# Attention output formed transposed, from 64-key pieces of the values, with probabilities divided before they are turned

## The chip, the cores and the metric

One core of a Trainium2 chip runs the whole program. The metric is device time in microseconds; smaller is better. TensorE is PE, VectorE is DVE, ScalarE is ACT, GpSimd is POOL, and SyncE is SP, which here only issues transfers.

## The reference

Three residual layers follow each other on x, 16 batches of 64 tokens by 512, in float32: cross attention to 512 keys, self attention with 16 heads of 32 and relative position terms, and a soft mixture of 16 experts. The change touches the second.

```python
def _L0_attn_ref(hidden_states, Wq, bq, Wk, bk, Wv, bv, Wo, bo, rel_emb, ...):
    q, k, v = shape_heads(hidden_states @ Wq + bq), ...
    scores = jnp.einsum('bhsd,bhkd->bhsk', q, k) / jnp.sqrt(jnp.float32(hd * scale_factor))
    ...
    scores = scores + c2p / bias_scale
    scores = scores + p2c.swapaxes(-1, -2) / bias_scale
    probs = jax.nn.softmax(scores.astype(jnp.float32), axis=-1).astype(q.dtype)
    ctx = jnp.einsum('bhsk,bhkd->bhsd', probs, v)
    ctx = ctx.swapaxes(1, 2).reshape(B, S, D)
    return ctx @ Wo + bo
...
x = x + _L0_xattn_ref(_layernorm(x, axis=-1), ctx_1024, mask_BxS2_bk0, ...)
x = x + _L0_attn_ref(_layernorm(x, axis=-1), ...)
x = x + _L0_ffn_ref(_layernorm(x, axis=-1), ...)
return x
```

## The kernel before

The program runs in phases, each a block that all engines enter together: `phase_queries` and `phase_context` (cross attention), `phase_projections` and `phase_attention` (self attention), `phase_norms` and `phase_routing_and_experts` (experts). Within a phase each engine runs its own list in order, and semaphores order them against each other. The 1,024 tokens are T = 8 tiles of P = 128 tokens, two batches of 64 each.

`phase_projections` leaves queries and keys by heads in `QTh` and `KTh`, and the values in `XT` (128 tokens of a tile by 512 in four chunks of 128 columns, tokens on partitions; `XT` is called `V` in `phase_attention`). Its SP list (L740 to L762) stores the products of relative positions to `scr_c2p` and `scr_p2c`, loads the first NREL = 3 tiles back (`load_relative`, two transfers to `c2p` and four to `p2c` a tile) and waits for the last stores.

`phase_attention` does, for each tile t:

- POOL copies the tile's queries to `q_of` (L1079). PE makes the scores of 16 heads in 64 small matmuls (L1105) and adds the turned `p2c` with eight transposes (L1110). The scores need four banks, and there is one set of them, so `scores(t+1)` waits until DVE has read those of t (`sc_ready`).
- DVE adds `c2p` while it reads the banks into `sc` (L1164) and takes the maximum (L1171); POOL subtracts it in place (L1089); ACT takes the exponential into `pr` (L1199); DVE sums it (L1187) and takes the reciprocal (L1189).
- PE turns `pr` in eight transposes (L1120), ACT evacuates them in two halves to `prT` (L1222). ACT has copied the values to `v_bd`, in blocks with zeros between so that a contraction over 128 partitions keeps two heads apart (L1208). PE multiplies (L1135, 32 matmuls, 64 columns out of one and 64 values wide), tokens on partitions, in `o_bank`.
- DVE multiplies `o_bank` with the reciprocals into `hatt` (L1178). PE turns that in four transposes (L118), ACT copies it to `AT` (L1229), which `phase_norms` multiplies with Wo.

The order on each engine is written out. PE's loop at t is `scores(t)`, `turn_probs(t-2)`, `turn_attended(t-3)`, `attend(t-2)`. DVE's is add and maximum of t, scaling of t-2, sum and reciprocal of t-1. POOL's is the queries of t+1, the subtraction of t. ACT's is the value copies and, behind the evacuation of t-2, the exponential of t-1, then the `AT` copy of t-3. `sc`, `pr`, `prT`, `q_of` are double. SP loads Wo first, then the relative terms of tiles 3 to 7, each once DVE has read the tile three before, and then the first expert weights (4 MB, L1070).

## Time and profile before

| | us |
|---|---|
| median of 3 runs | 560.51 |
| lowest and highest | 559.08, 564.01 |
| the profiled execution | 563.65 |
| its span | 561.9 |
| busy: PE, DVE, ACT, POOL | 492.7, 285.1, 211.2, 174.8 |
| mean granted clock of TensorE | 0.939 |
| `phase_attention`, from its first transfer to its last copy | 309.18 to 363.21 |

Times within the trace are microseconds from the span's start. A busy PE is not a PE at its peak, since its ends are modelled. Idle time carries the name of what ended it. The granted clock is given as a share of 2.4 GHz; its two levels are 0.50 and 1.00.

### The profile page before, as it was taken

The page shows a single profiled execution, that of the slowest core. Times are in us where ns is not written, and L with a number is a line of the kernel's source. Part 1 is how long each engine was busy: PE and PEld are TensorE (multiplying, and loading weights), DVE is VectorE, ACT ScalarE, POOL GpSimd, SP SyncE. Part 2 cuts the span into 40 slices and gives each one's busy share as a digit, 9 for nine tenths or more (in the row PEclk, how much of TensorE's full clock was granted, in tenths as well). Part 3 has the DMA queues.
Part 4 walks back from the last instruction along what each step waited for, and adds up shares of the span by engine and source line. Part 5 has one row for each costly group of instructions (what it writes and reads, how often), then busy time and mean ns, then how long its engine had stood idle before and what let it go on. Part 6 is the DMA issues. An engine that isn't in the chain of part 4 may idle for free. (4 is left out here: it accounts for less than half of the span.)

```text
span 561.9 us, 9046 instructions
## 1 busy us (share of the span) xinstructions
PE 492.7 (88%) x3560; PEld 342.0 (61%) x3560; DVE 285.1 (51%) x519; ACT 211.2 (38%) x403; POOL 174.8 (31%) x159
## 2 busy tenths in 40 slices
PE   7799989999987999999995698697977995699997
PEld 3377765655544778777774587565854544583454
DVE  1774025434435883343551598688657860005555
ACT  0152133423334433243430386742244651223333
POOL 0003343112002355800000544167444320006773
PEclk9969999999996999999999598988997998699999
DMA  7980001543835000155567789020000005700111
GB/s 279 333 342 0 1 0 38 220 192 150 308 141 161 9 1 0 53 163 167 162 189 225 198 199 367 17 71 1 1 1 0 0 2 143 230 1 20 38 39 56
DMA packets 21993, 63.51 MB, mean 113 GB/s; under 512 B 2368, under 2 KB 3904, under 8 KB 19776
## 3 DMA queue, kind: packets, MB, share of 16 engines
q1 hardware_dynamic: 21952, 62.95, 34.0%
q8 instruction: 28, 0.46, 0.3%
q14 instruction: 13, 0.11, 0.1%
HBM read 50.35 MB, written 12.58 MB: 112 GB/s over the span
## 5 line engine op out<-in xcount | busy, mean ns | idle before, releaser
L1656 POOL TENSOR_TENSOR so_lo<-so,so_hi 128x512 fp32r<-128x512 f32 x28 | 35.2, 1288 | 61.8 <-ACT so_hi L1737 61.8
L1750 DVE TENSOR_TENSOR so<-bank,M 128x512 f32<-128x512 f32 x32 | 22.1, 692 | 54.1 <-PE bank L1694 50.6
L1682 PE MATMUL bank<-SI,WR 128*128 128x256 f32 x128 | 31.0, 407 | 11.6 <-ACT Hs L1731 10.6
L1682 PEld LDWEIGHTS bank<-SI,WR 128*128 128x128 f32 x128 | 26.2, 206 | 16.8 <-ACT Hs L1731 11.0
L1023 ACT ACTIVATE qp<-bank 128x320 f32<-128x320 f32 x32 | 22.3, 805 | 29.2 <-PE bank L884 29.2
L547 PEld LDWEIGHTS bank<-ident,ctx 128*128 128x128 f32 x256 | 27.8, 141 | 8.2 <-issue 7.0
L980 DVE COPY qp<-bank 128x320 f32<-128x320 f32 x32 | 22.0, 774 | 19.7 <-PE bank L884 19.7
L547 PE MATMUL bank<-ident,ctx 128*128 128x128 f32 x256 | 30.1, 275 | 1.6 <-PEq L268 0.9
L1737 ACT ACTIVATE so_hi<-so 128x512 fp32r<-128x512 f32 x32 | 20.2, 633 | 29.7 <-PE bank L1712 18.3
L1546 PE MATMUL bank<-d_bd,XN 128*128 128x512 f32 x64 | 30.5, 621 | 1.0 <-DVE SI L1602 1.0
L606 DVE COPY ctxT<-bank 128x512 f32<-128x512 f32 x32 | 22.0, 689 | 17.5 <-PE bank L547 17.2
L531 POOL TENSOR_SCALAR mask_bias<-mask 128x512 f32<-128x512 uint8 x8 | 11.9, 1489 | 59.1 <-DVE sm L612 45.2
L558 PE MATMUL bank<-ctxT,QT 128*64 128x512 f32 x128 | 29.2, 598 | 1.1 <-ACT ctxT L641 1.1
L575 PE MATMUL bank<-ctx,probT 128*64 128x512 f32 x128 | 28.9, 593 | 0.7 <-ACT probT L651 0.7
L1079 POOL COPY q_of<-QTh 128x256 f32<-128x256 f32 x16 | 5.9, 399 | 72.7 <-POOLq L738 72.7
L641 ACT ACTIVATE ctxT<-bank 128x512 f32<-128x512 f32 x32 | 19.0, 597 | 18.5 <-PE bank L547 18.5
L767 POOL TENSOR_TENSOR xA_lo<-AT,xA_hi 128x512 fp32r<-128x512 f32 x8 | 10.7, 1332 | 49.0 <-ACT xA_hi L985 49.0
L1089 POOL TENSOR_TENSOR sc<-sc,hsmax 128x1024 f32<-128x1024 f32 x8 | 15.2, 1902 | 24.5 <-DVE hsmax L1171 24.5
L1342 PE MATMUL bank<-MU,XNT 128*128 128x256 f32 x64 | 17.1, 414 | 6.4 <-ACT XNT L1393 4.0
L1164 DVE TENSOR_TENSOR sc<-bank,c2p 128x1024 f32<-128x1024 f32 x8 | 15.0, 1879 | 15.0 <-PE bank L1110 15.0
L612 DVE TENSOR_TENSOR sm<-bank,mask_bias 128x512 f32<-128x512 f32 x8 | 5.5, 691 | 33.6 <-PE bank L558 33.6
L1105 PE MATMUL bank<-KTh,q_of 32*64 32x64 f32 x512 | 9.1, 270 | 15.3 <-POOL q_of L1079 7.7
(243 smaller groups left out, 1134.4 us busy)
## 6 DMA issues: line engine op xcount, KB each, us to landing
ctx<-in_ctx SPq DMA_DIRECT2D x16, 1024.0 KB, 6.9
scr_c2p<-qp SPq DMA_DIRECT2D x8, 640.0 KB
scr_p2c<-qp SPq DMA_DIRECT2D x8, 640.0 KB
c2p<-scr_c2p SPq DMA_DIRECT2D x16, 256.0 KB, 4.0
p2c<-scr_p2c SPq DMA_DIRECT2D x32, 128.0 KB, 4.2
...
```

Of the source, the lines that this page charges most:

```text
L547: last = pe.transpose(turn_banks[i % 4][:, k * P:(k + 1) * P], ctx[t % 3][:, b, k, c * P:(c + 1) * P], ident[:, :])
L558: last = pe.matmul(s_bank[64 * b:64 * b + 64, :], QT[:, c, t * P + 64 * b:t * P + 64 * b + 64], ctxT[t % 2][:, b, c, :], start=(c == 0), s ...
L575: last = pe.matmul(o_bank[64 * b:64 * b + 64, :], probT[t % 2][:, k, 64 * b:64 * b + 64], ctx[t % 3][:, b, k, :], start=(k == 0), stop=(k ...
L606: dve.tensor_copy(ctxT[t % 2][:, i // NC, i % NC, :], turn_banks[i % 4][:, :]).then_inc(turned_read[0], 1)
L641: act.activation(ctxT[t % 2][:, i // NC, i % NC, :], turn_banks[i % 4][:, :], ACT.Copy).then_inc(turned_read[1], 1)
L980: read_positions(dve, n - LAG, 0, lambda o, i: dve.tensor_copy(o, i))
L1023: read_positions(act, n - LAG, 1, lambda o, i: act.activation(o, i, ACT.Copy))
L1546: pe.matmul(si_banks[c][:, :], XN[:, t, c * P:(c + 1) * P], d_bd[t % 2][:, :, :], start=True, stop=True).then_inc(si_done, 1)
L1656: eng.tensor_tensor(so_lo[n % NSO][:, :], so[n % NSO][:, :], so_hi[n % NSO][:, :].bitcast(F32), ALU.subtract).then_inc(ready, 1)
L1682: last = pe.matmul(bank[e % 4][:, 0:B * SL], W1[:, e, c, :], SI[:, c, e, :, :], start=(c == 0), stop=(c == NC - 1))
L1737: act.activation(so_hi[n % NSO][:, :], so[n % NSO][:, :], ACT.Copy).then_inc(so_hi_ready, 1)
L1750: dve.tensor_tensor(so[n % NSO][:, :], bank[g][:, :], b2x[:, g, :], ALU.add).then_inc(so_ready, 1)
```

## The change

PE now forms the output of a tile transposed, heads' columns on partitions, so that it goes to `AT` without a turn. For that the values are the weights of the matmul (64 keys by 32 columns of a head) and the turned probabilities stream. A contraction over 64 partitions replaces the one over 128 with zero blocks, so `v_bd`, its memsets and copies go. Where batch and head pair lie in different halves of the partitions, the values are read from `VX`, a copy of `XT` with the halves swapped, made by four transfers of 256 KB that SP issues at the end of `phase_projections`.

With tokens along the free dimension the reciprocals can't be applied behind the product; so POOL multiplies `pr` with them in place before it is turned, behind the subtraction of the next tile, and `turn_probs` waits for that (`scaled`). DVE's scaling, PE's `turn_attended` and `hatt` go. The query copies move from POOL to ACT. ACT's loop is now exponential of t-1, queries of t+1, evacuation of t-2 and, behind the attend of the same tile, its copy to `AT`. PE's loop is `scores(t)`, `turn_probs(t-2)`, `attend(t-2)`, and `attend` waits for the `AT` copy of the tile before.

```diff
@@ -163,6 +163,9 @@
             with bc:
                 XT = sbc("XT", [P, NC, TOK])
 
+                VX = sbc("VX", [P, 2, TOK])
+                vx_loaded = [sem(f"vx_loaded{u}") for u in range(2)]
+
...
@@ -758,6 +761,12 @@
                         sp.wait_ge(qp_stored[u], 16 * 3)
                 if n >= NQ - NREL:
                     load_relative(sp, n - NQ + NREL)
+            for half in range(2):
+                sp.wait_ge(v_ready, NI * (half + 1))
+                there = slice(512 * half, 512 * half + 512)
+                for x in range(2):
+                    sp.dma_start(VX[64 * x:64 * x + 64, :, there],
+                                 XT[64 - 64 * x:128 - 64 * x, 2 * x:2 * x + 2, there]).then_inc(vx_loaded[half], 16)
...
@@ -1023,25 +1032,21 @@
                     read_positions(act, n - LAG, 1, lambda o, i: act.activation(o, i, ACT.Copy))
 
 
-def phase_attention(nc, a, sem, retire, sb, over, banks, ident, transposes, V, QTh, KTh, c2p, p2c, AT,
+def phase_attention(nc, a, sem, retire, sb, over, banks, ident, V, VX, vx_loaded, QTh, KTh, c2p, p2c, AT,
                     rel_loaded, load_relative, Wo, W1, wo_loaded, w1_loaded):
 
 
-    v_bd = [sb(f"v_bd{u}", [P, 2, 8, 2, HD]) for u in range(2)]
     sc = [sb(f"sc{u}", [P, H, S]) for u in range(2)]
     pr = [sb(f"pr{u}", [P, H, S]) for u in range(2)]
     prT = [over(f"prT{u}", [P, 8, P], "hWv", u, F32) for u in range(2)]
     q_of = [sb(f"q_of{u}", [P, G, 2, S]) for u in range(2)]
-    att = [sb(f"hatt{u}", [P, D]) for u in range(2)]
     smax = [sb(f"hsmax{u}", [P, H]) for u in range(2)]
     ssum = [sb(f"hssum{u}", [P, H]) for u in range(2)]
     srec = [sb(f"hsrec{u}", [P, H]) for u in range(2)]
 
 
-    s_bank, p_banks, o_bank, at_bank = banks[:, 0:4, :], (banks[:, 4, :], banks[:, 5, :]), banks[:, 6, :], banks[:, 7, :]
-
-    v_zero = sem("v_bd_zero")
-    vbd_ready = sem("v_bd_ready")
+    s_bank, p_banks, o_banks = banks[:, 0:4, :], (banks[:, 4, :], banks[:, 5, :]), banks[:, 6:8, :]
+
...
@@ -1072,23 +1076,19 @@
 
         @block.gpsimd
         def _(pool):
-            def queries(t):
-                if t >= 2:
-                    pool.wait_ge(sc_done, t - 1)
-                for b in range(2):
-                    pool.tensor_copy(q_of[t % 2][:, :, b, :].rearrange("p g (i w) -> p g i w", i=NI),
-                                     QTh[:, :, t // 4, :, 2 * (t % 4) + b, :]).then_inc(q_ready, 1)
-
-            for u in range(2):
-                queries(u)
-                pool.memset(v_bd[u][:, :, :, :, :], 0.0).then_inc(v_zero, 1)
-            for t in range(T):
-                if 1 <= t < T - 1:
-                    queries(t + 1)
-                pool.wait_ge(smax_ready, t + 1)
-                pool.tensor_tensor(sc[t % 2][:, :, :], sc[t % 2][:, :, :],
-                                   smax[t % 2][:, :].unsqueeze(2).broadcast_to([P, H, S]), ALU.subtract
-                                   ).then_inc(shifted, 1)
+            def over_keys(t, factor, op):
+                return factor[t % 2][:, :].unsqueeze(2).broadcast_to([P, H, S]), op
+
+            for t in range(T + 1):
+                if t < T:
+                    pool.wait_ge(smax_ready, t + 1)
+                    pool.tensor_tensor(sc[t % 2][:, :, :], sc[t % 2][:, :, :], *over_keys(t, smax, ALU.subtract)
+                                       ).then_inc(shifted, 1)
+                if t:
+                    v = t - 1
+                    pool.wait_ge(srec_ready, t)
+                    pool.tensor_tensor(pr[v % 2][:, :, :], pr[v % 2][:, :, :], *over_keys(v, srec, ALU.mult)
+                                       ).then_inc(scaled, 1)
             retire(pool)
 
         @block.tensor
@@ -1113,7 +1113,7 @@
                 last.then_inc(sc_done, 1)
 
             def turn_probs(t):
-                pe.wait_ge(pr_ready, t + 1)
+                pe.wait_ge(scaled, t + 1)
                 if t:
                     pe.wait_ge(prT_ready, 2 * t)
                 for n in range(8):
@@ -1123,39 +1123,35 @@
                         last.then_inc(pr_turned, 1)
 
             def attend(t):
-                pe.wait_ge(vbd_ready, 4 * (t + 1))
+
                 if t:
-                    pe.wait_ge(att_ready, t)
+                    pe.wait_ge(AT_ready, t)
+                if t % NI == 0:
+                    pe.wait_ge(vx_loaded[t // NI], 32)
                 for n in range(8):
                     if n % 4 == 0:
                         pe.wait_ge(prT_ready, 2 * t + n // 4 + 1)
-                    h = 4 * (n % 2) + n // 2
+                    h4, q = n // 2, n % 2
+                    cols = slice(32 * h4, 32 * h4 + 32)
+                    here = slice(t * P + 32 * h4, t * P + 32 * h4 + 32)
                     for b in range(2):
-                        o = o_bank[64 * b:64 * b + 64, :].rearrange("p (x h d) -> p x h d", x=2, h=8)
-                        last = pe.matmul(o[:, :, h, :], prT[t % 2][:, n, 64 * b:64 * b + 64],
-                                         v_bd[t % 2][:, b, h, :, :], start=(n == 0), stop=(n == 7),
-                                         skip_group_check=True)
+                        for x in range(2):
+                            rows = slice(64 * x, 64 * x + 64)
+                            last = pe.matmul(o_banks[cols, x, q * P + 64 * b:q * P + 64 * b + 64],
+                                             V[rows, 2 * x + q, here] if b == x else VX[rows, q, here],
+                                             prT[t % 2][rows, n, 64 * b:64 * b + 64], start=True, stop=True)
                 last.then_inc(pv_done, 1)
 
-            def turn_attended(t):
-                pe.wait_ge(att_ready, t + 1)
-                if t:
-                    pe.wait_ge(AT_ready, t)
-                transposes(pe, at_bank, att[t % 2], NC).then_inc(att_turned, 1)
-
-            for t in range(T + 3):
+            for t in range(T + 2):
                 if t < T:
                     scores(t)
-                if 2 <= t < T + 2:
+                if t >= 2:
                     turn_probs(t - 2)
-                if t >= 3:
-                    turn_attended(t - 3)
-                if 2 <= t < T + 2:
                     attend(t - 2)
 
         @block.vector
         def _(dve):
-            for t in range(T + 2):
+            for t in range(T + 1):
                 if t < T:
 
                     dve.wait_ge(sc_done, t + 1)
...
@@ -1169,25 +1165,14 @@
                     if t >= 2:
                         dve.wait_ge(shifted, t - 1)
                     dve.tensor_reduce(smax[t % 2][:, :], sc[t % 2][:, :, :], AX_X, ALU.max).then_inc(smax_ready, 1)
-                if t >= 2:
-                    v = t - 2
-                    dve.wait_ge(srec_ready, v + 1)
-                    dve.wait_ge(pv_done, v + 1)
-                    if v >= 2:
-                        dve.wait_ge(att_turned, v - 1)
-                    dve.tensor_tensor(att[v % 2][:, :].rearrange("p (n d) -> p n d", n=H),
-                                      o_bank.rearrange("p (n d) -> p n d", n=H),
-                                      srec[v % 2][:, :].unsqueeze(2).broadcast_to([P, H, HD]), ALU.mult
-                                      ).then_inc(att_ready, 1)
-                if 1 <= t <= T:
+                if t:
                     v = t - 1
                     dve.wait_ge(pr_ready, t)
                     if v >= 2:
-                        dve.wait_ge(att_ready, v - 1)
+                        dve.wait_ge(scaled, v - 1)
                     dve.tensor_reduce(ssum[v % 2][:, :], pr[v % 2][:, :, :], AX_X, ALU.add).then_inc(ssum_ready, 1)
                     dve.wait_ge(ssum_ready, t)
-                    dve.reciprocal(srec[v % 2][:, :].rearrange("p (x q h) -> p h q x", x=2, q=2),
-                                   ssum[v % 2][:, :].rearrange("p (h q x) -> p h q x", h=4, q=2)).then_inc(srec_ready, 1)
+                    dve.reciprocal(srec[v % 2][:, :], ssum[v % 2][:, :]).then_inc(srec_ready, 1)
 
         @block.scalar
         def _(act):
...
@@ -1195,25 +1180,25 @@
                 act.wait_ge(shifted, t + 1)
                 if t >= 2:
                     act.wait_ge(pr_turned, 2 * (t - 1))
-                    act.wait_ge(ssum_ready, t - 1)
                 act.activation(pr[t % 2][:, :, :].rearrange("p n j -> p (n j)"),
                                sc[t % 2][:, :, :].rearrange("p n j -> p (n j)"), ACT.Exp,
                                scale=ATT_SCALE).then_inc(pr_ready, 1)
 
-            def values(t):
+            def queries(t):
                 if t >= 2:
-                    act.wait_ge(pv_done, t - 1)
+                    act.wait_ge(sc_done, t - 1)
                 for b in range(2):
-                    for x in range(2):
-                        act.activation(v_bd[t % 2][64 * x:64 * x + 64, b, :, x, :].rearrange("p (c h) d -> p c h d", c=2),
-                                       V[64 * b:64 * b + 64, 2 * x:2 * x + 2, t * P:(t + 1) * P]
-                                       .rearrange("p c (h d) -> p c h d", h=4), ACT.Copy).then_inc(vbd_ready, 1)
-
-            act.wait_ge(v_zero, 2)
-            for t in range(T + 3):
-                if 1 <= t <= T:
-                    values(t - 1)
-                if 2 <= t < T + 2:
+                    act.activation(q_of[t % 2][:, :, b, :].rearrange("p g (i w) -> p g i w", i=NI),
+                                   QTh[:, :, t // 4, :, 2 * (t % 4) + b, :], ACT.Copy).then_inc(q_ready, 1)
+
+            queries(0)
+            queries(1)
+            for t in range(1, T + 2):
+                if t <= T:
+                    exps(t - 1)
+                if t < T - 1:
+                    queries(t + 1)
+                if t >= 2:
                     v = t - 2
                     if v >= 2:
                         act.wait_ge(pv_done, v - 1)
@@ -1222,12 +1207,10 @@
                         act.activation(prT[v % 2][:, 4 * k:4 * k + 4, :],
                                        p_banks[k].rearrange("p (h n) -> p h n", h=4), ACT.Copy
                                        ).then_inc(prT_ready, 1)
-                if 1 <= t <= T:
-                    exps(t - 1)
-                if t >= 3:
-                    act.wait_ge(att_turned, t - 2)
-                    act.activation(AT[:, :, (t - 3) * P:(t - 2) * P],
-                                   at_bank.rearrange("p (c n) -> p c n", c=NC), ACT.Copy).then_inc(AT_ready, 1)
+                    act.wait_ge(pv_done, v + 1)
+                    act.activation(AT[:, :, v * P:(v + 1) * P].rearrange("p (x q) n -> p x q n", x=2),
+                                   o_banks[:, :, 0:256].rearrange("p x (q n) -> p x q n", q=2), ACT.Copy
+                                   ).then_inc(AT_ready, 1)
 
 
```

## Rows read from the trace of the kernel before

**Rows 1.** The page: busy us, share of the span and instructions of each engine.

```profile
PE 492.7 (88%) x3560; PEld 342.0 (61%) x3560; DVE 285.1 (51%) x519; ACT 211.2 (38%) x403; POOL 174.8 (31%) x159
```

**Rows 2.** Busy times by stretch: us and instructions per engine, clock, DMA share, GB/s.

```profile
316.00:322.00 6.00, 3.93 (x106) 3.33 (x99) 3.86 (x4) 2.60 (x5) 2.90 (x4) 0.50 0.76 191
328.00:334.00 6.00, 5.94 (x132) 5.46 (x130) 5.89 (x8) 5.17 (x11) 3.55 (x5) 1.00 0.81 200
```

**Rows 3.** Groups by line from 308 to 366 us: busy, mean ns | idle before, releaser.

```profile
L1208 ACT ACTIVATE v_bd<-XT 64x256 f32<-64x256 f32 x32 | 13.2, 412 | 20.2 <-POOL v_bd L1084 19.6
...
L1187 DVE TENSOR_REDUCE hssum<-pr 128x16 f32<-128x1024 f32 x8 | 9.7, 1209 | 0.0
...
L1199 ACT ACTIVATE pr<-sc 128x1024 f32<-128x1024 f32 x8 | 8.5, 1058 | 3.1 <-POOL sc L1089 2.9
...
L1178 DVE TENSOR_TENSOR hatt<-bank,hsrec 128x512 f32<-128x512 f32 x8 | 5.5, 684 | 2.8 <-PE bank L1135 2.8
...
L1189 DVE RECIPROCAL hsrec<-hssum 128x16 f32<-128x16 f32 x8 | 2.0, 256 | 0.3
```

**Rows 4.** Timeline, one tile: start us, us, engine, line, operation [idle before].

```profile
333.84 1.84 DVE L1164 TENSOR_TENSOR sc<-bank,c2p 128x1024 f32<-128x1024 f32 x1
...
335.71 1.22 DVE L1171 TENSOR_REDUCE hsmax<-sc 128x16 f32<-128x1024 f32 x1
...
335.82 1.08 PE L1105 MATMUL bank<-KTh,q_of 32*64 32x64 f32 x64 [0.60 <-DVE sc L1164]
...
336.83 1.16 PE L1110 MATMUL bank<-ident,p2c 128*128 128x128 f32 x8
...
337.01 1.90 POOL L1089 TENSOR_TENSOR sc<-sc,hsmax 128x1024 f32<-128x1024 f32 x1 [2.43 <-DVE hsmax L1171]
...
337.83 1.04 PE L1120 MATMUL bank<-ident,pr 128*128 128x128 f32 x8
...
338.52 1.09 ACT L1222 ACTIVATE prT<-bank 128x512 f32<-128x512 f32 x2 [0.92 <-PE bank L1120]
...
338.86 1.87 DVE L1164 TENSOR_TENSOR sc<-bank,c2p 128x1024 f32<-128x1024 f32 x1
...
339.26 1.15 PE L1135 MATMUL bank<-v_bd,prT 128*64 128x64 f32 x32
```

**Rows 5.** Timeline at the lower clock level, 315 to 326 us.

```profile
315.25 1.28 PE L1105 MATMUL bank<-KTh,q_of 32*64 32x64 f32 x64 [2.06 <-DVE sc L1164]
...
318.46 1.88 DVE L1164 TENSOR_TENSOR sc<-bank,c2p 128x1024 f32<-128x1024 f32 x1 [2.10 <-PE bank L1110]
...
323.46 1.47 PE L1120 MATMUL bank<-ident,pr 128*128 128x128 f32 x8
...
323.70 1.92 DVE L1164 TENSOR_TENSOR sc<-bank,c2p 128x1024 f32<-128x1024 f32 x1 [0.69 <-PE bank L1110]
...
325.26 1.15 PE L1135 MATMUL bank<-v_bd,prT 128*64 128x64 f32 x32 [0.34 <-ACT prT L1222]
```

**Rows 6.** Timeline around the last tile's scores.

```profile
348.39 0.73 PE L1105 MATMUL bank<-KTh,q_of 32*64 32x64 f32 x31 [1.98 <-issue]
...
351.07 1.92 DVE L1164 TENSOR_TENSOR sc<-bank,c2p 128x1024 f32<-128x1024 f32 x1 [2.02 <-PE bank L1110]
```

**Rows 7.** Timeline, the stage's last operation.

```profile
362.61 0.60 ACT L1229 ACTIVATE AT<-bank 128x512 f32<-128x512 f32 x1 [1.85 <-PE bank L118]
```

**Rows 8.** Timeline of SP's queue at the stage's start.

```profile
301.66 4.21 SPq L183 DMA_DIRECT2D p2c<-scr_p2c  x2
...
306.55 1.24 SPq L183 DMA_DIRECT2D p2c<-scr_p2c  x2
309.18 0.39 SPq L1066 DMA_DIRECT2D M<-in_hWo  x1
```

**Rows 9.** Waits of SP's queue, 280 to 312 us: us, times, longest.

```profile
SPq L762 <- DMA scr_p2c<-qp: 0.8, 1, 0.8
```

**Rows 10.** One line's instructions: duration ns min/median/max, first and last start.

```profile
L1403 DVE TENSOR_TENSOR Wo_lo<-M,Wo_hi x4: 679/1023/1776, 364.2 to 367.1; 128x512 fp32r<-128x512 f32 x4
```

11 lines of the change are left out of this document (5 added, 6 removed).

## The prediction

> **What bounds the kernel now.** The change lives in one stage, the self-attention of `phase_attention`. The page [rows 1] says that TensorE is busy 88% of the span and VectorE 51%, but these are means over five stages, and the chain that ended last reaches back no further than the expert stage, so neither view says what this stage waits for. I went on to the busy times by stretch [rows 2]: from 328 to 334 us VectorE (DVE) is busy 5.89 of 6 us at full granted clock, and from 316 to 322 the clock stands at 0.50, the lower of its two levels (1.2 GHz), with PE idle before each tile's scores. Then the groups by line [rows 3] for prices, and the timeline of one tile [rows 4] for the order. Call the start of the score add (L1164) of tile t D(t). From 333.84 to 338.86 one period is 5.02 us, filled on DVE by add, maximum, `hatt` scaling, sum and reciprocal. So DVE sets the pace here, and PE, with 1.08 + 1.16 + 1.04 + 1.15 us for scores, relative transposes, turn and attend beside the `hatt` transposes, is close behind. At half clock [rows 5] the pace is 5.24 us (318.46 to 323.70), set by "add read, then scores and relative transposes", 315.25 to 318.46. D(7) comes late: PE stopped for 1.98 us in the middle of the scores of the last tile, for nothing the profile names, and D(7) is at 351.07 [rows 6]. D(7) minus D(2) is 27.4 us.
>
> **What is removed.** On DVE the scaling L1178, 0.684 us a tile [rows 3]. On PE the four transposes of `hatt` (L118). On ScalarE (ACT) the four `v_bd` copies of 0.412 us, 1.65 us a tile, replaced by two query copies that POOL did; a copy of twice the partitions and the same 256 columns I take at 0.41 us too (nothing in the lane-parallel rows makes it longer), 0.82 us a tile. It is covered: ACT does it while POOL is in its second pass. At the stage's start it costs about 0.1 us more than POOL's. DVE alone could now run at 1.87 + 1.22 + 1.21 + 0.26 us and small gaps, 4.66 us.
>
> **What is added in the loop.** POOL gets a second pass over 128x1024, of the form of L1089: 1.90 us. More than its price, its place matters. Before, turning a tile's probabilities waited for the exponential only. Now it waits for the sum, the reciprocal and this product, and POOL does the product of tile t-1 only behind the subtraction of tile t. Behind this wait on PE, in order, stand the turn, `attend(t-1)` and then `scores(t+2)`, without which DVE has no D(t+2). The loop, from rows 4: D(t) to the start of the subtraction 3.17 us (337.01 - 333.84); subtraction 1.90, product 1.90, hand-over 0.03: 7.0. The sum and reciprocal of t-1 are done by 4.66, so they don't decide. From the start of the turn to the end of the attend the row has 2.58 us (337.83 to 339.26 + 1.15), with the `hatt` transposes inside; the evacuations start 0.69 us behind the turn and take 1.09, then half an attend (0.57) and 0.1 hand-over: 2.45 us without them. Hand-over 0.05. Scores to the next add 2.2 us (335.82 to 336.83 + 1.16, and 0.04). Sum 11.7 us from D(t) to D(t+2), 5.85 a tile, against 10.04 for two tiles before. The tiles go in pairs: the one behind finds its product done and costs only PE's 2.45 + 0.05 + 2.2 = 4.7 us, the other 7.0, with PE idle about 2.3 us.
>
> The new attend has 32 matmuls a tile as the old (1.15 us, 36 ns each). They use 64 rows by 32 columns of the array, no row here has that form. Bounds: 17 ns each, as the 64 score matmuls in 1.08 us [rows 4], which would end the attend 0.3 us earlier, and 72 ns, if two row halves don't overlap, which would end it 0.6 to 0.9 us later. I take 36 ns, the nearest row, since each group of four uses only two places of the array in turn.
>
> **From D(0) to the end.** Up to D(2) the order is as before: no scores wait for a turn yet. The turn of tile 0 starts at D(1) + 7.0 = D(2) + 1.76. At half clock turn and attend take 2.95 us (323.46 to 325.26 + 1.15) and scores 3.21 [rows 5]: D(3) = D(2) + 7.97, or + 6.46 at full clock; I take 7.6. Then D(4) = D(3) + 4.7 and D(7) = D(3) + 2 x 11.7. D(7) - D(2) = 31.0 us, +3.6 against 27.4. To this I add 1.0 for the stop of PE at the last scores (before, it cost 2.1; now it may fall into idle time or not), and 0.7 for clock: before, half clock followed an idle of 1.98 us [rows 6]; idles of 2.3 us now come ahead of two turns before D(7), each worth nothing to 1.5 us (0.5 on turn and attend, 1.0 on scores). Sum of the loop: +5.3.
>
> Tail: D(7) + 5.07 subtraction done, exponential 1.06, sum 1.21, reciprocal 0.26, product 1.90, turn to attend 2.45, AT copy 0.6, hand-overs: D(7) + 12.8. Before, the last AT copy ends at 363.21 [rows 7], D(7) + 12.1. +0.7.
>
> **The four VX transfers.** They move 1 MB, needed only at `attend(0)`, some 14 us on, so their landing is hidden; rows of tile 3's bias are needed later still. Their issue is not. SP issues its last load at 306.55 and is through at 307.79, then waits 0.8 us for the stores [rows 8, 9], and all engines enter the stage together at 309.18. Four more issues at 0.60 each run to 310.2, over the 308.6 at which that wait ended by 1.65. Low end: 0.39 each (the Wo row), +0.75. High end: one of them is held as the pair at 301.66, which took 4.21 us for two, 3.6 longer: +5.2. I take +2.0.
>
> **Sum.** 2.0 + 0.1 + 5.3 + 0.7 = +8.1 us. Against the profiled execution (563.65 us) that is 571.8. The median of the runs, 560.51, lies 3.1 lower, and the forecast for a median is 568.6 us.
>
> **Rivals.**
> (A) *DVE keeps the pace*: POOL's product is never late at PE. Then each period from D(2) on is 4.66, five times -0.36 = -1.8, and with 2.8 for issues, start and tail +1.0: 561.5 us, not slower. For it speaks that DVE is the fullest engine in rows 2. It decides when the loop of two tiles is under 10.04, so 1.66 us shorter than I have it; POOL's product would have to take some 0.25 us. Chance 0.12.
> (B) *SP held at VX*: +5.2 in place of 2.0, 571.8 us. For it: the three pairs before show such a hold; against: by 307.8 only one store is left in the queue. 0.13.
> (C) *The clock stays low*: each of the pairs at 7.0 + 2.95 + 0.05 + 3.21 = 13.2, so 2 x 1.5 instead of 0.7, D(3) at 7.97, the whole stop of PE, half clock in the tail: +12.4, 572.9 us. For it: rows 2, where it stood at 0.50 with PE idling once a tile; against: the new order has one idle time in two tiles, and from 328 on the clock stood at 1.00. 0.12.
> (D) *Cheap attend*: 0.3 less at D(3), D(5), D(7) and in the tail (-1.2), and the stop and clock absorbed (-1.7): +5.2, 565.7 us. 0.15.
> (E) *POOL and DVE hinder each other*: the product now lies beside L1164. L1403, a DVE add-type operation with both inputs in SBUF beside a busy POOL, goes from 0.68 to as much as 1.78 us [rows 10]. L1164 reads one input from PSUM, and the reductions beside the subtraction stay at 1.22, which speaks against. If it costs 0.5 to 1.1 us at four places: +10 to +12.5, 571.8 us in the middle. 0.08.
> The forecast itself holds 0.40, with its own range of 566 to 571.
>
> The Trainium skill, "TensorEngine Tiling (Array Packing)", Available Configurations, counts eight independent tiles for 64 rows by 32 columns, against two for the old form; taken at its word that is rival D. The Trainium skill, "GPSIMD Engine Reference", 4.1 Engine selection, advises against elementwise products of two inputs on GpSimd, about twice as slow there as on VectorE, and its Specifications tell of contention with VectorE instructions that have two SBUF inputs. By that rule the added pass is dear where it was put (the trace agrees with its 1.90 us for L1089), and the contention is rival E.
>
> **Range and chances.** A difference under about 1% (5.6 us) can't be told from none here. Slower by over 1%: 0.34 of the forecast, B, C and E: 0.67. Within 1%: the low edge of the forecast, nearly all of D, most of A: 0.28. Faster: 0.05, the rest of A and D. The low bounds (issue 0.75, D(3) at 6.46, stop absorbed, cheap attend) come to about +2; the high ones of B and C to over +15. I leave out A's lower part and the joint mishaps: 562.5 to 574.
>
> **What would show it.** The idle time ahead of the turn (L1120) should go to the POOL product, 1.5 to 2.5 us for about every second tile, and the score adds should lie 7.0 and 4.7 us apart. POOL's product: 1.90 us. VX: four issues by SP of about 0.6 us, and the first score matmul 2 us later. The `hatt` group gone, and DVE's share in the middle of the stage down to about 80%. I am wrong if score adds follow at 4.7 throughout, if the turn never waits for POOL, or if SP is past VX before the stores have landed.

## The result, and the profile after

The changed kernel takes 582.21 us (median of 4, 580.57 to 586.98) against 560.86 for the kernel before on the same chip: a ratio of 1.038, 95% interval 1.0334 to 1.0426, so it is slower by some 21 us. The profiled execution is 583.29 us, its span 581.5, against 563.65 and 561.9: +19.6 us in the traces. The forecast was +8.1. Ratios here and below are of fast runs alone; a few executions of some kernels fell in a slower state, and those stay in the medians.

The page, first line, answers to [rows 1]: TensorE has 224 records more, DVE and ScalarE (ACT) less work, POOL more.

```profile
PE 497.6 (86%) x3784; PEld 346.2 (60%) x3784; DVE 279.2 (48%) x511; ACT 204.7 (35%) x387; POOL 182.5 (31%) x149
```

Groups by line in the stage (as [rows 3]). The product L1090 has the price that was forecast, and the score add L1160 beside it has not grown (1,879 to 1,892 ns). But the attend now has two groups, about 512 records in place of 256, and the turn L1120 has gone from 291 to 376 ns a record.

```profile
L1090 POOL TENSOR_TENSOR pr<-pr,hsrec 128x1024 f32<-128x1024 f32 x8 | 15.2, 1901 | 0.8 <-DVE hsrec L1175 0.8
...
L1160 DVE TENSOR_TENSOR sc<-bank,c2p 128x1024 f32<-128x1024 f32 x8 | 15.1, 1892 | 35.3 <-PE bank L1110 35.3
L1140 PE MATMUL bank<-prT,XT 64*32 64x64 f32 x250 | 14.7, 261 | 1.1 <-ACT prT L1207 1.1
L1140 PE MATMUL bank<-prT,VX 64*32 64x64 f32 x251 | 14.6, 262 | 0.0
...
L1120 PE MATMUL bank<-ident,pr 128*128 128x128 f32 x64 | 13.3, 376 | 6.8 <-POOL pr L1090 6.8
```

SP's queue at the stage's start (as [rows 8]): four VX issues in 3.33 us, and the stage opens at 310.37 in place of 309.18, 1.2 us later.

```profile
306.39 3.33 SPq L768 DMA_DIRECT2D VX<-XT  x4
310.37 0.55 SPq L1070 DMA_DIRECT2D M<-in_hWo  x1
```

The score adds of tiles 2 to 7 (as in [rows 4 to 6]). They lie 8.43, 5.89, 9.82, 11.06 and 7.78 us apart; D(7) - D(2) is 42.98 us in place of 27.37.

```profile
324.85 1.90 DVE L1160 TENSOR_TENSOR sc<-bank,c2p 128x1024 f32<-128x1024 f32 x1 [0.69 <-PE bank L1110]
...
333.28 1.90 DVE L1160 TENSOR_TENSOR sc<-bank,c2p 128x1024 f32<-128x1024 f32 x1 [3.87 <-PE bank L1110]
...
339.17 1.90 DVE L1160 TENSOR_TENSOR sc<-bank,c2p 128x1024 f32<-128x1024 f32 x1 [1.32 <-PE bank L1110]
...
348.99 1.90 DVE L1160 TENSOR_TENSOR sc<-bank,c2p 128x1024 f32<-128x1024 f32 x1 [5.25 <-PE bank L1110]
...
360.05 1.90 DVE L1160 TENSOR_TENSOR sc<-bank,c2p 128x1024 f32<-128x1024 f32 x1 [6.50 <-PE bank L1110]
...
367.83 1.90 DVE L1160 TENSOR_TENSOR sc<-bank,c2p 128x1024 f32<-128x1024 f32 x1 [3.21 <-PE bank L1110]
```

What PE waited for, in total, times, longest: beside POOL's product ahead of the turn there are 8.6 us with no releaser ("issue"), in place of the 1.98 of [rows 6].

```profile
PE bank L1105 <- issue: 7.7, 3, 3.8
PE bank L1120 <- POOL pr L1090: 6.8, 3, 3.8
...
PE bank L1110 <- issue: 0.9, 1, 0.9
```

I call these waits without a releaser stops. One by one, in the timeline of PE: in the last transpose of tile 4's scores and in the scores of tiles 5, 6 and 7.

```profile
338.75 0.38 PE L1110 MATMUL bank<-ident,p2c 128*128 128x128 f32 x1 [0.94 <-issue]
...
346.54 0.51 PE L1105 MATMUL bank<-KTh,q_of 32*64 32x64 f32 x11 [2.56 <-issue]
...
357.39 0.72 PE L1105 MATMUL bank<-KTh,q_of 32*64 32x64 f32 x28 [3.83 <-issue]
...
365.34 0.76 PE L1105 MATMUL bank<-KTh,q_of 32*64 32x64 f32 x46 [1.31 <-issue]
```

Busy times by stretch (as [rows 2]): from 346 to 352 us, behind the second stop, the clock stands at 0.50, the 1.2 GHz level, and at 0.58 from 358 to 364, behind the third, so PE's 5.46 and 6.00 us of "busy" there are for the most part work at half pace. DVE, busy 5.89 of 6 us at one place of [rows 2], is busy 2.98 and 3.91 here.

```profile
346.00:352.00 6.00, 5.46 (x71) 4.98 (x74) 2.98 (x2) 1.20 (x3) 0.16 (x1) 0.50 1.03 387
...
358.00:364.00 6.00, 6.00 (x106) 5.39 (x99) 3.91 (x3) 1.49 (x3) 0.71 (x1) 0.58 0.01 3
```

The tail (the last copy to `AT`, as [rows 7]) ends at 383.12, D(7) + 15.3, against D(7) + 12.1 before.

```profile
382.52 0.60 ACT L1211 ACTIVATE AT<-bank 128x512 f32<-128x512 f32 x1 [1.12 <-PE bank L1140]
```

The difference of the traces is then: 1.2 at the start, 15.6 from D(2) to D(7), 3.2 in the tail, 20.0 in all; what lies outside these three makes up the -0.4 that is left.

### The profile page after: what moved, and what is told of

Its sections match the earlier page's. It is cut to its first block and busy times, and to the rows that moved or that the text cites. A ratio compares the mean times of both kernels' runs of the same rounds, so it can differ in the third digit from the quotient of the medians.

```text
span 581.5 us, 9446 instructions
## 1 busy us (share of the span) xinstructions
PE 497.6 (86%) x3784; PEld 346.2 (60%) x3784; DVE 279.2 (48%) x511; ACT 204.7 (35%) x387; POOL 182.5 (31%) x149
## 5 line engine op out<-in xcount | busy, mean ns | idle before, releaser
L1085 POOL TENSOR_TENSOR sc<-sc,hsmax 128x1024 f32<-128x1024 f32 x8 | 15.2, 1901 | 111.0 <-DVE hsmax L1167 111.0
L1665 PE MATMUL bank<-SI,WR 128*128 128x256 f32 x128 | 29.6, 394 | 11.4 <-ACT Hs L1714 10.5
L1665 PEld LDWEIGHTS bank<-SI,WR 128*128 128x128 f32 x128 | 25.2, 199 | 16.2 <-ACT Hs L1714 10.9
L1160 DVE TENSOR_TENSOR sc<-bank,c2p 128x1024 f32<-128x1024 f32 x8 | 15.1, 1892 | 35.3 <-PE bank L1110 35.3
L1105 PE MATMUL bank<-KTh,q_of 32*64 32x64 f32 x512 | 10.0, 283 | 21.6 <-ACT q_of L1191 9.8
L1105 PEld LDWEIGHTS bank<-KTh,q_of 32*64 32x64 f32 x512 | 8.2, 174 | 23.7 <-ACT q_of L1191 12.7
## 6 DMA issues: line engine op xcount, KB each, us to landing
WR<-in_w SPq DMA_DIRECT2D x1, 4096.0 KB, 13.8
```

Source lines behind the costliest of these rows:

```text
L1665: last = pe.matmul(bank[e % 4][:, 0:B * SL], W1[:, e, c, :], SI[:, c, e, :, :], start=(c == 0), stop=(c == NC - 1))
```

## Experiments

"Stops" are PE's waits without a releaser in the stage. The median and the ratio to the kernel before on the same chip are from the runs, the last two columns from the profile. "In the ratio" below means the difference of two ratios, times 561 us.

| | us | ratio (95%) | D(7) - D(2) | stops |
|---|---|---|---|---|
| before | 560.86 | | 27.4 | 2.0 |
| changed | 582.21 | 1.038 (1.0334 to 1.0426) | 43.0 | 8.6 |
| a_no_product | 574.07 | 1.0225 (1.0157 to 1.0292) | 38.9 | 7.5 |
| a_wide | 573.17 | 1.0172 (1.0101 to 1.0243) | 33.5 | 0 |
| a_np_wide | 564.41 | 1.0048 (1.0005 to 1.0091) | 27.5 | 1.0 |
| a_late_w1 | 575.46 | 1.0235 (1.0187 to 1.0283) | 36.5 | 5.1 |
| a_lag3 | 570.9 | 1.0161 (1.0110 to 1.0213) | 30.3 | 1.8 |
| a_shift2 | 574.9 | 1.0176 (1.0108 to 1.0243) | 34.4 | 0 |
| a_order | 582.65 | 1.0366 (1.0333 to 1.0399) | 39.1 | 7.8 |
| a_fill | 584.62 | 1.042 (1.0386 to 1.0454) | 42.3 | 3.8 |
| b_vx | 565.08 | 1.0055 (1.0025 to 1.0085) | 26.5 | 2.0 |
| b_product | 581.67 | 1.0385 (1.0320 to 1.0449) | 35.3 | 0 |
| b_more | 570.47 | 1.0111 (1.0065 to 1.0156) | 29.0 | 0.7 |
| b_late_w1 | 559.25 | 0.9964 (0.9927 to 1.0000) | 25.6 | 0 |
| b_shift2 | 561.11 | 0.9974 (0.9935 to 1.0012) | 25.2 | 0.7 |
| best | 567.39 | 1.0108 (1.0071 to 1.0145) | 26.3 | 0 |
| best_vx | 563.89 | 1.0042 (1.0011 to 1.0073) | 26.3 | 0 |
| best2 | 562.45 | 1.0001 (0.9964 to 1.0039) | 24.8 | 0.6 |

Names with a_, and the three called best, start from the changed kernel, those with b_ from the one before. In the diffs, `...` marks what is cut. Two theories run through the expectations: "place", that the loop through POOL's product costs the time, and "instructions", that PE's longer list does, through its stops and the low clock behind them.

### The product's place

**a_no_product**

```diff
-                if t:
-                    v = t - 1
-                    pool.wait_ge(srec_ready, t)
-                    pool.tensor_tensor(pr[v % 2]..., *over_keys(v, srec, ALU.mult)).then_inc(scaled, 1)
...
-                pe.wait_ge(scaled, t + 1)
+                pe.wait_ge(pr_ready, t + 1)
...
```

> The changed kernel without the second pass of POOL; the turn waits for the exponential again, as before the change. It leaves out the division by the sums. Theory 'place' (the loop over subtraction, product, turn, attend, scores sets the pace of D(3) to D(7)): the turn never waits for POOL (6.8 us of PE idle goes), score adds follow at 5 to 6 us, D(7) - D(2) falls from 43.0 to 28 to 32 us and the tail is 2 to 3 us shorter: 565 to 569 us. Theory 'instructions' (PE's list is 32 records a tile longer in the attend, and it is stops for nothing the profile names, 8.6 us in this stage, and the low clock behind them that cost the time): the stops and half clock stay, D(7) - D(2) is 36 us or more, 573 us or more.

8.7 us less in the ratio, of some 21: less than theory "place" wanted, and in the range of "instructions" (574.07 us, D(7) - D(2) 38.9). The stops stay (0.39, 1.74, 3.75 and 1.61 us, in the same places of the list), and so does half clock behind them. So the product's place is one cost, and there is another as large.

**a_lag3** keeps every operation and every instruction, and moves the turn and the attend one tile back.

```diff
-    pr = [sb(f"pr{u}", [P, H, S]) for u in range(2)]
+    pr = [sb(f"pr{u}", [P, H, S]) for u in range(3)]
...
-                if t >= 2:
-                    turn_probs(t - 2)
-                    attend(t - 2)
+                if t >= 3:
+                    turn_probs(t - 3)
+                    attend(t - 3)
...
```

> The changed kernel with turn and attend one tile later in PE's and ScalarE's lists (three buffers for the probabilities), so that the product of a tile is done before PE gets to its turn; all work and all instructions stay. Theory 'place': PE no longer waits for POOL, the pace is PE's 2.8 + 2.2 = 5.0 us and the stops, D(7) - D(2) 28 to 33 us; the tail grows by one tile's turn and attend, 1 to 3 us: 568 to 574 us. Theory 'instructions': stops and low clock stay as they are, 577 us or more.

By place's range: 570.9 us, D(7) - D(2) 30.3, and no wait for POOL at all. The stops fell too, to two short ones in the attend, which "instructions" did not allow. But the order of PE's list changed with the edit, so the stops fell elsewhere, and this run does not tell what the loop costs from what the stops cost. Waits of PE:

```profile
PE bank L1140 <- ACT prT L1207: 7.3, 7, 2.2
...
PE bank L1140 <- issue: 1.8, 2, 1.1
```

It waits 7.3 us for the evacuation now, which stands behind the exponential in ACT's list; that comes back below.

**b_product**, the division alone in the kernel before:

```diff
+                if t:
+                    product(t - 1)
+            product(T - 1)
...
-                pe.wait_ge(pr_ready, t + 1)
+                pe.wait_ge(scaled, t + 1)
...
-                    dve.tensor_tensor(att..., o_bank..., srec..., ALU.mult).then_inc(att_ready, 1)
+                    dve.tensor_copy(att[v % 2][:, :], o_bank).then_inc(att_ready, 1)
...
```

> The kernel before with one part of the change alone: POOL multiplies the probabilities with the reciprocals behind the next subtraction, the turn waits for it, and DVE only copies the product of the values. The attend, v_bd, the transposes of hatt and the query copies on POOL stay. Theory 'place': the loop over subtraction, product, turn, attend and scores is there without the longer attend: score adds 7 and 4.7 to 5.0 us apart, D(7) - D(2) 30 to 33 us instead of 27.4, 566 to 571 us. Theory 'instructions' alone: 561 to 563 us, as the list is no longer than before.

A miss for both theories: 581.67 us, as much as the whole change, with no stop. The trace points to the order in ACT's list. In it, as in the kernel before, the exponential of tile t-1 stands behind the evacuation of t-2, and with the product ahead of the turn that closes a loop over one tile, not over two. The timeline of all engines for one turn of it:

```profile
339.05 1.09 PE L1130 MATMUL bank<-ident,pr 128*128 128x128 f32 x8 [2.32 <-POOL pr L1085]
...
339.80 1.08 ACT L1228 ACTIVATE prT<-bank 128x512 f32<-128x512 f32 x2 [2.65 <-PE bank L1130]
...
340.91 1.06 ACT L1205 ACTIVATE pr<-sc 128x1024 f32<-128x1024 f32 x1
...
342.40 1.21 DVE L1194 TENSOR_REDUCE hssum<-pr 128x16 f32<-128x1024 f32 x1
...
343.97 1.90 POOL L1085 TENSOR_TENSOR pr<-pr,hsrec 128x1024 f32<-128x1024 f32 x1 [2.02 <-DVE hsrec L1196]
...
345.93 0.88 PE L1130 MATMUL bank<-ident,pr 128*128 128x128 f32 x6 [2.30 <-POOL pr L1085]
```

Turn 339.05, evacuation 339.80, exponential 340.91, sum 342.40, product 343.97, next turn 345.93: 6.88 us a tile, every tile, and two such turns in the tail (26.1 us from D(7) to the next phase, before 12.4). The change had put the exponential ahead of the evacuation, and so this run is no clean test of its loop. It shows that the pass is dear with the old order; what the reordering alone is worth, no run here shows.

### The attend's instructions

**a_wide**

```diff
-                    for b in range(2):
-                        for x in range(2):
-                            last = pe.matmul(o_banks[cols, x, q * P + 64 * b:q * P + 64 * b + 64],
-                                             V[...] if b == x else VX[...], prT[t % 2][rows, n, 64 * b:64 * b + 64], ...)
+                    for x in range(2):
+                        last = pe.matmul(o_banks[cols, x, q * P:q * P + P], V[rows, 2 * x + q, here],
+                                         prT[t % 2][rows, n, :], start=True, stop=True)
```

> The changed kernel with 16 matmuls of 128 columns in the attend instead of 32 of 64 (as many columns, half the instructions); it takes both batches' values from the same place, so half of the attended values are those of the other batch. Theory 'instructions': the unnamed stops of PE in the stage fall from 8.6 to 2 to 4 us, the clock stays high, 568 to 573 us. Theory 'place': only what the attend itself is shorter by is gained, 0.2 to 0.5 us a tile and some of the stops; 578 to 581 us, with PE still waiting for POOL's product ahead of the turn.

11.7 us less in the ratio, no stop at all, PE still waiting 11.4 us for POOL's product. DVE's score adds from tile 3 on:

```profile
333.17 1.92 DVE L1158 TENSOR_TENSOR sc<-bank,c2p 128x1024 f32<-128x1024 f32 x1 [2.96 <-PE bank L1110]
...
337.67 1.80 DVE L1158 TENSOR_TENSOR sc<-bank,c2p 128x1024 f32<-128x1024 f32 x1
...
346.38 1.91 DVE L1158 TENSOR_TENSOR sc<-bank,c2p 128x1024 f32<-128x1024 f32 x1 [4.24 <-PE bank L1110]
...
351.37 1.90 DVE L1158 TENSOR_TENSOR sc<-bank,c2p 128x1024 f32<-128x1024 f32 x1 [0.41 <-PE bank L1110]
...
359.12 1.90 DVE L1158 TENSOR_TENSOR sc<-bank,c2p 128x1024 f32<-128x1024 f32 x1 [3.19 <-PE bank L1110]
```

With D(2) at 325.65 they are 7.52, 4.50, 8.71, 4.99 and 7.75 us apart, 33.5 in all, near the forecast's 32.7 (7.6, 4.7, 7.0, 4.7, 7.0 and 1.7 for stop and clock). The pairs are those of the forecast; that the totals agree so well is in part luck, since 1.0 of the 32.7 was for a stop that did not come, and the long intervals of the pairs are 8.71 and 7.75 in place of 7.0. The edit halves the records of the attend and moves every later place in PE's list, so it does not tell a shorter list from one whose stops fall elsewhere; a_shift2 below does.

**a_np_wide** has both edits.

> The changed kernel with both: no second pass of POOL, and 16 wide matmuls in the attend. It leaves out the division, and half of the attended values are of the other batch. Singly these two gave 8 and 9 to 12 us of the 21. If they are two costs that add up, the sum is about before plus the VX transfers, 563 to 566 us, with no unnamed stop and score adds at 4.7 to 5.0 us. If they overlap (both work through the same stops and the same low clock), the second gives much less than its 8: 569 us or more.

564.41 us, ratio 1.0048: 18.6 us of the loss gone in the ratio, against 8.7 and 11.7 singly. The two costs nearly add up, and what is left is what b_vx costs alone. Between a_wide and this run, with no stop and one short one, the product is the only difference: 7.0 us in the ratio, 6.0 in D(7) - D(2). That is the cleanest price of the loop.

**b_vx** adds the four VX transfers to the kernel before (and a wait for them in the next phase).

> The kernel before with the four VX transfers issued at the end of the projections, as in the changed kernel, and nothing that uses them. My sum had +2.0 us for the issue; the changed kernel's trace has the stage open 1.2 us later. Every theory: +1 to +2 us, within 1% of before. If the time rises by 4 us or more, the transfers also disturb what follows and part of the loss is theirs.

+3.1 us in the ratio (1.4 to 4.8), more in the middle than the 1 to 2 expected; in its trace the stage opens at 311.37, 2.2 us later.

**b_more** adds 14 matmuls of 8 columns a tile ahead of the turn:

```diff
+                for i in range(14):
+                    pe.matmul(p_banks[0][0:32, 8 * i:8 * i + 8], ident[:, 0:32], ident[:, 32:40], start=True, stop=True)
```

> The kernel before with 14 added matmuls of 8 columns ahead of each tile's turn, which makes PE's list longer by 28 records a tile, nearly as much as the change did (32 less 4), with little array work. Results are not used. Theory 'instructions': unnamed stops of PE appear at a constant distance in the list, 4 to 8 us in sum with the low clock behind, 569 us or more. Rival: the list's length costs only its issue time, 28 records of some 24 ns or 0.7 us a tile, and the pace goes from 5.02 to at most 5.7 us: 563 to 567 us, stops of 2 us as before.

```profile
352.33 0.73 PE L1105 MATMUL bank<-KTh,q_of 32*64 32x64 f32 x43 [0.73 <-issue]
```

Against "instructions" as I had put it: this is the only stop, in the scores of tile 7. The pace is 5.46 to 5.82 us for tiles 2 to 6, so 28 records cost about 0.5 us a tile to issue. A tile here has 144 records on PE, as many as in the changed kernel, so a longer list does not bring stops by itself. The time rose more than the rival allowed, though: 6.2 us in the ratio, of which D(7) - D(2) has 1.6.

**a_order** gives four places of the array turns instead of two, with the same 32 matmuls:

```diff
-                for n in range(8):
-                    h4, q = n // 2, n % 2
-                    for b in range(2):
+                for k, q, b in [(k, q, b) for k in range(2) for q in range(2) for b in range(2)]:
+                    for h4 in (2 * k, 2 * k + 1):
+                        n = 2 * h4 + q
```

> The changed kernel with the attend's 32 matmuls in another order, so that four places of the array take turns rather than two; same instructions. If the attend's length is the array's (two places in turn), it falls from 1.55 us at full clock towards 0.9, and the kernel is 3 to 6 us shorter: 576 to 579 us. If it is the issue of 64 records at some 24 ns, it stays at 1.55 and so does the time, 581 to 583 us.

The attend's busy time in single tiles, first of the changed kernel at 0.50 and 1.00, then of a_order at 1.00 and 0.50:

```profile
328.00:331.00 3.00, 2.39 (x64) 2.15 (x64) 0.50 0.92 213
334.00:336.00 2.00, 1.53 (x64) 1.34 (x64) 1.00 0.04 8
```

```profile
336.00:337.60 1.60, 1.10 (x64) 0.90 (x64) 1.00 0.01 5
343.40:345.30 1.90, 1.57 (x64) 1.36 (x64) 0.50 0.81 205
```

1.53 to 1.10 us at full clock and 2.39 to 1.57 at half: the array's share is real. The Trainium skill, "TensorEngine Tiling (Array Packing)", Key Properties, has different tiles load and multiply in parallel; the trace agrees that matmuls on different places overlap, though four places in turn instead of two took off 28 to 34%, not half. Yet the median stays at 582.65, where 576 to 579 was expected. The stage was 5.5 us shorter in this profile and opened 3.0 us later, though everything ahead of it is the same; the runs do not let me give the attend's order a gain. Its stops are at the same places of the list as in the changed kernel, 7.8 us in all.

### The stops

**a_late_w1**: the 4 MB of expert weights are issued by SP at the start of `phase_norms`.

```diff
 def phase_attention(...):
...
-            sp.dma_start(W1[...], a["w1"]...).then_inc(w1_loaded, 16)
...
 def phase_norms(...):
...
+            sp.dma_start(W1[...], a["w1"]...).then_inc(w1_loaded, 16)
```

> The changed kernel with the 4 MB transfer of the first expert weights issued at the start of the next phase instead of in this stage. Theory 'transfer' (PE's unnamed stops come from its instructions being fetched behind that transfer): the stops of 2.56 and 3.83 us go, those of 0.94 and 1.31 us outside it stay, and with the clock the stage is 7 to 10 us shorter: 572 to 575 us, if the transfer costs nothing in the next phase. Theory 'instructions' without the transfer as a cause: the stops stay at 7 to 9 us in sum, 581 to 583 us. 'Place' says nothing on the stops and leaves the waits for POOL's product.

8.1 us less in the ratio. Theory "transfer" had the two long stops go and the short ones stay; they shrank instead. The stops in the timeline of PE:

```profile
337.65 0.38 PE L1108 MATMUL bank<-ident,p2c 128*128 128x128 f32 x1 [0.94 <-issue]
...
345.15 0.36 PE L1103 MATMUL bank<-KTh,q_of 32*64 32x64 f32 x11 [0.94 <-issue]
...
351.40 0.48 PE L1103 MATMUL bank<-KTh,q_of 32*64 32x64 f32 x28 [1.50 <-issue]
...
358.69 0.75 PE L1103 MATMUL bank<-KTh,q_of 32*64 32x64 f32 x46 [1.71 <-issue]
```

Same places in the list (the last 1, 11, 28 and 46 records of a group), but 0.94, 0.94, 1.50 and 1.71 us in place of 0.94, 2.56, 3.83 and 1.31. From one to the next there are 126 or 127 matmul records, each with its weight load: 11 + 8 + 8 + 64 + 36 = 127 from the second to the third, so 252 to 254 instructions, the waits between them not counted. The Trainium skill, "Runtime: NRT & Kernel Launch", Instruction fetch mechanics, has an engine's instructions come in blocks of 256, fetched ahead and mostly hidden; the distance agrees with that, and the "mostly hidden" does not hold in this stage.

The trace has these fetches too. The page of the changed kernel counts DMA packets, bytes and share by queue, and one queue carries instructions, 30 packets of 16,384 bytes:

```profile
q8 instruction: 30, 0.49, 0.4%
```

Nine of them start in the stage. By their own records in the trace, the last ones ahead of the four stops' ends end at 337.28, 345.08, 356.00 and 363.91, and PE goes on at 338.75, 346.54, 357.39 and 365.34: 1.47, 1.46, 1.39 and 1.43 us later. So it is for all 27 stops of the 18 kernels traced: each ends 1.2 to 1.6 us behind the end of such a packet. What the profile gave no name to is PE waiting for its next instructions.

How long a stop lasts then hangs on how early the packet comes. In the changed kernel the 4 MB are issued only behind the second stop's start:

```profile
345.49 0.59 SPq L1074 DMA_DIRECT2D WR<-in_w  x1
```

The third stop's packet falls into the 13.8 us of that transfer. It starts 1.46 us after PE has stopped, and without the transfer 1.03 us before: 3.83 us against 1.50. In a_no_product and a_order, which keep the transfer, this stop is 3.75 and 3.77 us. The second stop began at 343.98 with its packet under way since 343.74, both before the issue, so its 2.56 us are not shown to be the transfer's; it is 1.74 us in a_no_product and over there before the issue at 344.07.

**b_late_w1**, the same move in the kernel before:

> The kernel before with the expert weights' transfer issued at the start of the next phase. If the one stop of 1.98 us and the low clock behind it are that transfer's, D(7) - D(6) falls from 7.2 to 5.0 us and the kernel is 2 to 3 us shorter, 558.5 to 560 us against 561.8. If the stop's place is given by the list alone and only its size by the transfer, it stays at about 1 us and the gain is 1 to 1.5 us.

559.25 us, ratio 0.9964 (0.9927 to 1.0000), no stop, D(7) - D(6) 5.04 us instead of 7.16. The kernel before had issued the transfer at 340.36 and stopped at 346.41. b_late_w1 came out lowest of all versions, but the interval touches 1, so it is not shown to be faster than the kernel before.

**a_shift2** and **b_shift2** put 32 matmuls of 8 columns (128 instructions) behind the first tile's scores, once, so that everything behind them stands half a distance further on in the list:

```diff
+                if t == 0:
+                    for i in range(32):
+                        pe.matmul(p_banks[0][0:32, 8 * i:8 * i + 8], ident[:, 0:32], ident[:, 32:40], start=True, stop=True)
```

> The changed kernel with 32 matmuls of 8 columns (128 instructions with their weight loads) behind the first tile's scores, where PE waits for DVE anyway; results unused. Theory 'place of the cut' (a stop costs only if it falls into the scores, ahead of which PE has just waited, and is hidden elsewhere): the stops move by half of their distance, into the turns and attends, and their sum falls from 8.6 to 2 to 4 us: 573 to 579 us. Theory 'length' (a longer list has more stops wherever they fall): they move but stay 7 to 9 us in sum, 581 to 584 us.

574.9 us, though the added matmuls hold D(1) up by 1.4 us. All stops are gone, more than the 2 to 4 us of stops expected; nine packets of instructions start in this stage as well, and PE never waits for one. The score adds from tile 3 on:

```profile
334.99 1.91 DVE L1163 TENSOR_TENSOR sc<-bank,c2p 128x1024 f32<-128x1024 f32 x1 [3.48 <-PE bank L1110]
...
339.55 1.90 DVE L1163 TENSOR_TENSOR sc<-bank,c2p 128x1024 f32<-128x1024 f32 x1
...
348.12 1.91 DVE L1163 TENSOR_TENSOR sc<-bank,c2p 128x1024 f32<-128x1024 f32 x1 [4.00 <-PE bank L1110]
...
352.77 1.90 DVE L1163 TENSOR_TENSOR sc<-bank,c2p 128x1024 f32<-128x1024 f32 x1
...
361.29 1.90 DVE L1163 TENSOR_TENSOR sc<-bank,c2p 128x1024 f32<-128x1024 f32 x1 [3.95 <-PE bank L1110]
```

With D(2) at 326.94 they are 8.05, 4.56, 8.57, 4.65 and 8.52 us apart: the pairs of the forecast, 4.6 and 8.55 where it had 4.7 and 7.0. The 4 MB are still moved in this stage. So a third to a half of the loss (7.3 us by the medians, 11.4 in the ratio) hung on where the list is cut into these blocks, not on the work. And the doubled records cost little but through the stops: the ratio is 1.0176 here, with 64 records to an attend, and 1.0172 in a_wide, with 32, each to within some 4 us.

> The kernel before with the same 32 small matmuls behind its first scores. Theory 'place of the cut': the one stop of 1.98 us moves by half of the distance, and the kernel moves with it by up to 2 to 4 us in either sense, 558 to 566 us. Theory 'length': one stop of some 2 us stays, 561 to 563 us.

561.11 us, a stop of 0.74 us in an attend, D(7) - D(2) 25.2: no loss in spite of the added matmuls, as one 2 us stop went. "Place of the cut" fits both runs better than "length", but the reason it gave is not shown: a cut in the scores is not enough for a stop. If b_more's cuts lie 126 records apart, which is my estimate from the distances above, they fall in the scores of tiles 5, 6 and 7, and only the last shows a stop. What makes a packet of instructions start early enough or not, apart from the transfer at the third stop, stays open.

### The clock

**a_fill** puts three matmuls of 512 columns ahead of each turn's wait.

```diff
-                pe.wait_ge(scaled, t + 1)
                 if t:
                     pe.wait_ge(prT_ready, 2 * t)
+                for _ in range(3):
+                    pe.matmul(p_banks[0][:, :], ident[:, :], V[:, 0, 0:512], start=True, stop=True)
+                pe.wait_ge(scaled, t + 1)
```

> The changed kernel with three matmuls of 512 columns, whose result is thrown away, put into PE's idle time ahead of each tile's turn (before it waits for POOL's product). If the lower clock after PE's idle times is a cost of its own, turns take 1.09 us and attends 1.5 in place of 1.9 and 2.3, the mean clock of the stage rises, and the kernel is 2 to 6 us shorter though PE does more work: 576 to 580 us. If the clock is no cost of its own, the added work of about 1.3 us in the tight tiles makes it 583 to 588 us.

```profile
L1119 PE MATMUL bank<-XT,ident 128*128 128x512 f32 x48 | 23.2, 621 | 0.0
...
L1122 PE MATMUL bank<-ident,pr 128*128 128x128 f32 x64 | 8.3, 273 | 0.0
```

The groups by line show all turns at 273 ns a record (in the changed kernel 376), the attend takes about 1.42 us, and the mean clock from 310 to 376 us rose from 0.68 to 0.85. The kernel is no faster, 584.62 us: the filler has six records a tile (48 in eight) and takes 2.7 us of most tiles, twice what I gave it (I had again taken a matmul for one record). Inconclusive on what the clock is worth as such.

### Versions that compute the whole

**best** = a_lag3, a_order and a_late_w1 together. **best_vx** moves the VX transfers to the start of the stage. **best2** also puts queries first and the evacuation ahead of the exponential in ACT's list.

> The changed kernel with turn and attend one tile later (three buffers for the probabilities), the attend's matmuls ordered over four places of the array, and the expert weights' transfer in the next phase. Computes the whole. From the single runs: 570.9 for the first, less some 3 us for the stops and clock under the transfer, less 0.4 to 0.8 us a tile for the attend: 562 to 567 us. By theory 'place' it ends near before plus VX plus a longer tail; it beats before only if DVE's 4.66 us becomes the pace throughout.

> The lagged version with ordered attend and late expert weights, and with the VX transfers issued at the start of the attention stage rather than at the end of the one before. Nothing waits for them until the first attend, some 20 us on. It should take the issue's 1 to 3 us away: 564 to 566.5 us.

> The same, with the query copies first and the evacuation of the turned probabilities ahead of the exponential in ScalarE's list. If what held the lagged version at 5.26 us a tile was that order, PE's turn to attend falls to about 2.2 us, and DVE's 4.66 us sets the pace from D(3) on: 5 times 0.6 us less, 560 to 563.5 us. If DVE is held by the exponential that now comes later, the pace stays at 5.1 to 5.3 us, 564 to 567 us.

567.39, 563.89 and 562.45 us. The first two lie 5.2 to 5.3 us a tile, PE waiting 9.5 us for the evacuation; best2 has about the pace that DVE alone allows (4.66 us by the prediction's rows), its score adds from D(3) on 4.87, 4.70, 4.52 and 4.50 us apart:

```profile
330.41 1.92 DVE L1157 TENSOR_TENSOR sc<-bank,c2p 128x1024 f32<-128x1024 f32 x1 [1.67 <-PE bank L1107]
...
335.28 1.93 DVE L1157 TENSOR_TENSOR sc<-bank,c2p 128x1024 f32<-128x1024 f32 x1 [0.28 <-PE bank L1107]
...
339.98 1.94 DVE L1157 TENSOR_TENSOR sc<-bank,c2p 128x1024 f32<-128x1024 f32 x1
...
344.50 1.91 DVE L1157 TENSOR_TENSOR sc<-bank,c2p 128x1024 f32<-128x1024 f32 x1
...
349.00 1.83 DVE L1157 TENSOR_TENSOR sc<-bank,c2p 128x1024 f32<-128x1024 f32 x1
```

The pace is better than before by half a microsecond a tile, and a ratio of 1.0001 (0.9964 to 1.0039) is the same time: what is won there is paid at tile 3 (6.23 us from D(2), where a load of the relative terms was 0.9 us late) and in a tail longer by a tile's turn and attend (13.7 us against 12.4). Between best_vx and best2 lie 2.3 us in the ratio, with intervals that overlap, so the gain of ScalarE's new order is not clear of noise. No version of the new form beat the kernel before, and b_late_w1 has the lowest ratio of all.

## Why the prediction was wrong

The sign and the loop were right; the size was not, and 582 us lies outside 562.5 to 574. The step that failed is the term of 1.0 us for a stop of PE, which was held to be one stop at the last scores, as before. The runs showed four, 8.6 us in all, with low clock behind them; a_shift2, which has none, is 7 to 11 us faster. In the ratio the loss of some 21 us divides into about 11 for these stops (7 by the medians), 7 for the loop (forecast 3.6, 0.7 for clock and 0.7 in the tail) and 3 for VX (forecast 2.0).

- *The stop, +1.0*: the largest mis-sized term. The prediction took the 1.98 us of [rows 6] for a single event, "for nothing the profile names". It was PE waiting for a block of its instructions, and what it costs hangs on where PE's list is cut and on what the DMA queues carry. The change made PE's list longer by 28 records a tile and so moved the cuts. That length by itself is not the cause: b_more has as many records a tile and 0.7 us of stops. Why the new list's blocks came late four times running, beyond the transfer's part in the third, stays open.
- *"The new attend has 32 matmuls a tile as the old"*: wrong. The new code has 8 x 2 x 2 = 32 matmuls, the old 8 x 2 = 16. The profile shows 32 records a tile for the old (x256 for eight tiles), since these float32 matmuls leave two records each; the new ones leave 64. I set a count from the code beside a count from the trace. The "32 matmuls" of L1135 and the "64 small matmuls" of L1105 in the description of the kernel before are records too; the code has 16 and 32. The attend takes 1.42 to 1.53 us in place of 1.15 at full clock, 2.37 to 2.39 at half. In the total this matters little except by moving the cuts, as a_wide and a_shift2 have the same ratio.
- *The clock, +0.7*: too small. In a_shift2, with no stops, the pair's 13.13 us from D(3) to D(5) are 7.06 to the turn (forecast 7.0), 3.88 to the end of the attend (2.45) and 2.19 to the next add (2.25). The same stretch at full clock in tile 1 took 2.80, so 0.35 of the 1.43 missing came with the attend's own length and 1.1 with the lower clock: behind PE's wait of 2.53 us the turn still ran at full clock, and the attend, from 343.5 us, at 0.50. Rival C had that, as a mechanism, at 0.12. That its 13.2 us for a pair is so near 13.13 is luck: it had 2.95 and 3.21 where 3.88 and 2.19 were measured.
- *The loop through the product*: right. The turn of tile 0 started at D(2) + 1.79 (forecast 1.76), the product took 1.90, and the pairs are there in a_wide and a_shift2. Taking the product out where there are no stops to speak of (a_wide to a_np_wide) gives 7.0 us.
- *The start, +2.0*: 1.2 in the changed kernel's trace, 2.2 in b_vx's, 3.1 (1.4 to 4.8) by b_vx's ratio. Right in size. The four issues took 3.33 us in place of 2.4.
- *The tail, +0.7*: 3.2. The product of tile 7 was done at D(7) + 9.74 (some 9.7 by the forecast's terms), but PE was still at turn and attend of tile 6, for the most part at half clock and with twice the records in the attend: 4.3 us for 2.45.
- *ACT's query copies and rival E*: copies of 0.40 us, hidden; L1160 and L1090 did not hinder each other (1,892 and 1,901 ns). The prediction's "the trace agrees" on a dear pass on POOL rests on the 1.90 us alone: no row has the same product on VectorE, whose add of this shape, with one input in PSUM, takes 1.88.
- *Rival A*: a pace near DVE's 4.66 us over several tiles is reached only in best2, once the product has a tile more of time, the attend its better order and the evacuation its place.
